# Reordering the end of the attention and the opening of the FFN on ScalarE, TensorE and VectorE

## What was changed

Three engines' lists are reordered; no instruction is added or dropped, but some are split up in another way (`project_out(2, 0, 4)` into 0 to 2 and 2 to 8, `project_out(3)` into 0 to 1 and 1 to 8), and the waits on B's parts are made by halves. Pair 7 is taken out of the loops of ScalarE and VectorE and written behind them.

```diff
# ScalarE
-            for j in range(PAIRS):
+            for j in range(PAIRS - 1):
                 exps(j)
                 if j >= 1:
                     pt_part(j - 1)
...
+            pt_part(PAIRS - 2)
+            o_part(PAIRS - 3)
+            exps(PAIRS - 1)
+            square(17)
             o_part(PAIRS - 2)
             pt_part(PAIRS - 1)
             o_part(PAIRS - 1)
-            square(17)
             a_weight(0)
             a_weight(1)
+            square(18)
...
             xt_part(B, 0)
             xt_part(B, 1)
-            square(18)
             square(19)
-            gate_exps(0)
             xt_part(B + 1, 0)
             xt_part(B + 1, 1)
+            gate_exps(0)
...
             b_weight(0)
+            b_weight(1)
             zt_part(0)
-            b_weight(1)
             gate_exps(1)
             zt_part(1)
# TensorE
             transpose_p(PAIRS - 1)
+            total(a_total, A_PIECES, a_totalled, (rotated, 7))
             project_out(0, 6, 7)
             project_out(1, 6, 7)
             weigh_v(PAIRS - 1)
-            total(a_total, A_PIECES, a_totalled, (rotated, 7))
-            project_out(2, 0, 4)
+            project_out(2, 0, 2)
             project_out(0, 7, 8)
             project_out(1, 7, 8)
-            project_out(2, 4, PAIRS)
+            project_out(2, 2, PAIRS)
...
                     pe.wait_ge(b_scaled, 1)
-                    pe.wait_ge(bw_high, 2)
...
+                    if (b, half) == (0, 0) and k % 2 == 0:
+                        pe.wait_ge(bw_high, k // 2 + 1)
...
-                pe.wait_ge(bw_low, 2)
...
+                    if (b, half) == (0, 0) and k % 2 == 0:
+                        pe.wait_ge(bw_low, k // 2 + 1)
...
             pe.wait_ge(a_scaled, 1)
+            project_out(3, 0, 1)
             transpose_xn(B)
-            project_out(3, 0, PAIRS)
+            project_out(3, 1, PAIRS)
# VectorE
-            for j in range(PAIRS):
+            for j in range(PAIRS - 1):
                 maxima(j)
...
+            maxima(PAIRS - 1)
+            weight_half(10, 1)
+            pt_part(PAIRS - 2)
+            o_part(PAIRS - 3)
+            weight_half(11, 0)
+            invert(PAIRS - 1)
             o_part(PAIRS - 2)
-            weight_half(4 + PAIRS - 1, 1)
+            weight_half(11, 1)
             pt_part(PAIRS - 1)
+            one_scale(A_, a_total, a_totalled, a_scaled, None, None, None)
             o_part(PAIRS - 1)
             residual(0, 0)
-            one_scale(A_, a_total, a_totalled, a_scaled, None, None, None)
             residual(0, 1)
             token_moments(B)
             layer_norm(B)
-            residual(1, 0)
             ab_weight(a_hi, a_lo, A_PIECES, A_, aw_high, aw_low, 0)
             xt_part(B, 0)
             xt_part(B, 1)
+            residual(1, 0)
             ab_weight(a_hi, a_lo, A_PIECES, A_, aw_high, aw_low, 1)
             residual(1, 1)
             token_moments(B + 1)
...
             layer_norm(B + 1)
             choose(0)
+            one_scale(B_, b_total, b_totalled, b_scaled, A_, u_ab, SCALING)
             xt_part(B + 1, 0)
             xt_part(B + 1, 1)
-            one_scale(B_, b_total, b_totalled, b_scaled, A_, u_ab, SCALING)
             gate_z(0)
+            ab_weight(b_hi, b_lo, B_PIECES, B_, bw_high, bw_low, 0)
+            zt_part(0)
             choose(1)
-            zt_part(0)
-            ab_weight(b_hi, b_lo, B_PIECES, B_, bw_high, bw_low, 0)
             gate_z(1)
             ab_weight(b_hi, b_lo, B_PIECES, B_, bw_high, bw_low, 1)
             zt_part(1)
```

More of the change, by code:

```diff
@@ L1520, in _ @@
             weight_half(3, 0)
-            for j in range(PAIRS):
+            for j in range(PAIRS - 1):
                 maxima(j)
-                if j + 1 < PAIRS:
-                    e_part(j + 1)
+                e_part(j + 1)
                 if j != 5:
@@ L1536, in _ @@
                     o_part(j - 2)
-                if j + 1 < PAIRS:
-                    rotate(j + 1)
-                    qk_part(j + 1)
+                rotate(j + 1)
+                qk_part(j + 1)
                 if j == 4:
```

## The program it belongs to

```python
h = tok(x, ...)                      # two convolutions, group norms and GELUs: (16, 128, 1024)
h = h + attn(layernorm(h), Wq, Wk, Wv, Wo)      # 16 heads of 64, 128 tokens a sample, rotary, causal
h = h + ffn(layernorm(h), A_w, B_w, Wq_w, keys)

def ffn(x):
    scores = (x @ Wq_w.T) @ keys.T               # 64 experts
    top_vals, top_idx = top_k(scores, 16)
    gate = scattered softmax(top_vals)           # 64 weights, 16 of them not zero
    z = (x @ A_w.T).reshape(..., 64, 8)          # 64 experts of rank 8
    return ((z * gate[..., None]).reshape(..., 512) @ B_w.T) * 2.0
```

## Where the time went without the edit

| | |
|---|---|
| time, median of 3 runs | 201.5 us (200.96 to 202.44) |
| the profiled execution's own time | 200.59 us |
| its span | 198.8 us (slowest core; 197.2 to 198.8) |
| TensorE matmuls busy | 183.5 us, 92% of the span |
| VectorE busy | 156.4 us, 79% |
| ScalarE busy | 131.7 us, 66% |
| TensorE's granted clock, 152 to 160 us / 163 to 166 us | 0.79 / 0.50 (1.00 is full) |
| the chain that ended last | TensorE 59%, VectorE 25%, ScalarE 8%, issue 4%, DMA 3% |

### Its profile

The page is one execution under the profiler, slowest core; times in us unless marked ns, Lnnn a source line. Parts: engine busy times, 40 slices in busy tenths (PEclk is TensorE's granted clock), DMA queues, the critical chain, the costliest instruction groups (busy, mean ns, idle before and its releaser), DMA issues.

```text
span 198.8 us, 3280 instructions; the slowest of 8 cores (197.2 to 198.8 us)
## 1 busy us (share of the span) xinstructions
PE 183.5 (92%) x1243; PEld 120.2 (60%) x1243; DVE 156.4 (79%) x327; ACT 131.7 (66%) x193; POOL 15.4 (8%) x30
## 2 busy tenths in 40 slices
PE   7779999999999999999999999998985939999894
PEld 2468887777444467868868778773442425564353
DVE  1689797689789998989889888898770379888952
ACT  4799295987979968968958976958514078128100
POOL 1000101021310000001211201202100010100000
PEclk9999999999999999999999999999998887999999
DMA  4999991000999899555606426000000000000022
GB/s 57 205 328 337 321 315 59 0 2 0 244 265 320 232 284 307 157 127 185 186 30 211 129 86 211 5 0 0 0 3 0 0 0 2 3 0 0 3 106 106
DMA packets 4831, 23.97 MB, mean 121 GB/s; under 512 B 768, under 2 KB 1408, under 8 KB 2256
## 3 DMA queue, kind: packets, MB, share of 16 engines
q1 hardware_dynamic: 4656, 23.54, 39.6%
q10 hardware_dynamic: 160, 0.23, 0.8%
HBM read 22.72 MB, written 1.05 MB: 120 GB/s over the span
## 4 chain that ended last, share of the span: by engine, by line
PE 59%; DVE 25%; ACT 8%; issue 4%; DMA 3%; ACTq 0%; POOL 0%; DVEq 0%
PE banks L704 27%; PE banks L730 6%; DVE kq L1272 4%; ACT prob L551 4%; PE banks L740 4%; PE banks L802 4%; PE banks L818 3%; PE banks L809 3%; DVE vo_lo L1272 3%; DMA xn<-token_w 3%; DVE mx L1383 2%; PE banks L783 2%; DVE qk_lo L1143 2%; DVE qk L1368 2%; PE banks L856 2%
## 5 line engine op out<-in xcount | busy, mean ns | idle before, releaser
L704 PE MATMUL banks<-xt_hi,kq 128*128 128x256 f16 x256 | 45.4, 273 | 0.0
L463 ACT ACTIVATE square_out<-raw 128x2048 bf16<-128x2048 f32 x20 | 38.1, 1907 | 0.4
L704 PE MATMUL banks<-xt_lo,kq 128*128 128x256 f16 x128 | 34.9, 273 | 0.0
L441 ACT ACTIVATE kq<-raw,scl 128x2048 f16<-128x2048 f32 x12 | 23.9, 2002 | 13.1 <-DVEq L1325 10.5
L1272 DVE SCALAR_TENSOR_TENSOR kq<-raw,scl,kq 128x1024 f16<-128x1024 f32 (+1 forms) x20 | 29.7, 1491 | 0.5 <-ACT kq L441 0.2
L704 PEld LDWEIGHTS banks<-xt_hi,kq 128*128 128x128 f16 x256 | 25.2, 98 | 5.7 <-issue 1.7
L551 ACT ACTIVATE prob<-banks,nb,unscale 128x128 f32<-128x128 f32 x32 | 14.2, 453 | 10.8 <-DVE nb L1386 10.8
L1272 DVE SCALAR_TENSOR_TENSOR vo_lo<-raw,scl,vo_hi 128x1024 f16<-128x1024 f32 (+1 forms) x14 | 19.8, 1429 | 0.0
L441 ACT ACTIVATE vo_hi<-raw,scl 128x2048 f16<-128x2048 f32 x8 | 15.8, 2005 | 2.0 <-DVEq L1325 2.0
L730 PE MATMUL banks<-split,cwh_dup 128*128 128x512 f32 (+1 forms) x63 | 14.7, 375 | 2.4 <-DVE split L1143 1.2
L704 PEld LDWEIGHTS banks<-xt_lo,kq 128*128 128x128 f16 x128 | 12.5, 98 | 3.6 <-issue 2.3
(11 more groups left out here) (175 smaller groups left out, 361.8 us busy)
## 6 DMA issues: line engine op xcount, KB each, us to landing
raw<-w_all SPq DMA_DIRECT2D x20, 1024.0 KB, 8.0
out<-raw SPq DMA_DIRECT2D x3, 256.0 KB, 2.3
cst<-const SPq DMA_DIRECT2D x1, 320.0 KB, 6.9
xs<-x SPq DMA_DIRECT2D x1, 259.2 KB, 5.1
xs<-x SPq DMA_DIRECT2D x2, 128.0 KB, 5.2
out<-raw SPq DMA_DIRECT2D x2, 128.0 KB, 1.9
xs<-x SPq DMA_DIRECT2D x1, 252.8 KB, 6.0
xn<-token_w ACTq DMA_DIRECT2D x1, 128.0 KB, 5.0
```

Of the source, the lines that this page charges most:

```text
L441: return act.activation(dst, src, ACT.Copy, **kw)
L463: act.activation(square_out[:, :], raw[piece % RING][:, :], ACT.Square, accum_out=sq[:, sq_col(piece):sq_col(piece) + 1]).then_inc(squared, 1)
L704: last = pe.matmul(o, l, r, start=first, stop=end)
```

## Expected

TensorE was taken to set the end after the last attention pair, with VectorE becoming the limit after the change. Gains of 8.6 and 0.5 us less 3 give about 6 us: 195.4 us, range 193.0 to 198.4.

## Measured

Change in run time: -3.7%.

| | before | after |
|---|---|---|
| time, median of 4 runs | 201.23 us | 193.91 us |
| ratio after to before, 95% interval | | 0.9629 [0.9543, 0.9714] |
| span of the profiled execution, slowest core | 198.8 us | 191.1 us |
| TensorE matmuls busy | 183.5 us | 179.5 us |
| VectorE busy | 156.4 us | 156.0 us |

The change saves 7.3 us, 5.8 to 9.2 by the interval.

A forecast was written before the change was run, and what follows sets the result against it.

The forecast's parts named there:

- The wait for the square: After the last attention pair, TensorE waits 2.4 us for ScalarE's square of the second A piece; the change removes this wait.
- The wait for the first layer norm: TensorE's second standstill after the last attention pair, 3.0 us for the first FFN layer norm; the change removes it.
- Two low stretches: Low granted clock after each wait: 1.7 us more in the output projection, about 1.5 us more after the second wait.
- About 3 us given back: Part of the gain is lost as VectorE becomes the limit, at the second transposes and the second expert scores.
- at the second transposes: TensorE, with about 14.5 us of work after the first residual, waits about 1.4 us for VectorE's second layer norm.
- ahead of the second expert scores: B scale chain now precedes the second token block's low parts, which these scores await: 1.2 to 1.7 us.
- An earlier first residual: VectorE's first residual, at 157.05 us before, comes some 6 us earlier, with two third-projection heads before the first's last pair.
- the A scale chain: A 1.2 us VectorE chain moved ahead, deducted from the 16.6 us between first residual and second layer norm.
- No gain if both new waits lower the clock: Strongest way to no gain: new waits lower the clock, 1.7 us each, and the reciprocal delays transposes; 201.5 to 202 us.
- a later reciprocal: In the no-gain case, the reciprocal put behind a weight half delays the last transposes; no separate size given.

## Afterwards

### Why the prediction was nearly right in its number, and wrong in its second wait

The main cause: the first residual on VectorE came earlier, and what follows it hangs on VectorE's list and not on TensorE's waits. From the start of the last O weight on ScalarE to the last result (the tail) the kernel took 59.6 us and takes 52.76. On core 0 of the kernel before, VectorE's list ran from the first residual to the low part of the last B piece, 31.6 us with 2.2 us of standing still, none of it directly for TensorE; TensorE's products that need this part took the last 7.1 us. In the changed kernel VectorE's list holds TensorE up only to the low parts of the second sample's tokens, 20.4 us behind the first residual; from there TensorE is busy for 17.32 of 17.35 us. With only the front of the change (pair end, square, A total, A scale, cut of the third projection) the kernel took 193.39 us against 201.38 before, and this tail 52.54 us; with only the rest of it, 201.3 us. The front part of the diff is worth all of the gain, and the rest costs 0.2 us of the tail on top of it.

| part of the 6.85 us | us | how measured |
|---|---|---|
| the wait of TensorE for the square of the second A piece | 2.15 | the square moved alone: 19.06 to 16.90 us up to the first residual, at full clock |
| the low clock, about once a core | 1.7 | dummy products in both waits: 59.6 to 57.87 us |
| the cut of the third projection, the early A total and the reordered pair end | 2.0 | 16.90 to 14.91 us up to the first residual, not tried apart; of these, six matmuls at 0.215 us put behind the first projection's last pair are 1.3 us, an estimate from their pace in the trace |
| the A scale chain moved ahead of the first residual | 1.2 | put back alone: 37.63 to 38.81 us behind the first residual |
| the order behind the first residual and the B part | -0.2 | the whole change against its front alone: 52.76 against 52.54 us |

Point by point:

- *The wait for the square, 2.4 us, goes.* It went, and it was worth 2.15 us with the clock left out.
- *The wait for the first layer norm, 3.0 us, is won as well.* This is the step that failed. The wait went, but it was worth nothing, since VectorE's list held what came behind it: TensorE had the wait because it was ahead of VectorE. The kernel before shows it on its core 0, where the clock had stayed up behind that wait: TensorE came to the second sample's normed tokens too early as well, and waited 0.5 us more (both waits in one row: total, times, longest).

  ```profile
  PE banks L783 <- DVE xn L1240: 3.5, 2, 3.0
  ```

  Three changed kernels show it too. With the order behind the first residual and in the B part changed alone, that wait fell from 3.0 to 2.2 us, and the time stayed (201.3 against 201.38 us), though there the B part could have taken back what was won. The clean case: with the front alone and the A scale chain put back, TensorE's longest wait for normed tokens was 1.7 us, and the stretch from the first residual to the last result took 38.81 us, as it did in the old order at full clock. And moving one VectorE chain of 1.2 us in or out of that stretch moved it by 1.18 us, whatever TensorE waited.
- *Two low stretches, 1.7 and 1.5 us.* The first was right on the cores that had it. The second was sized from one core on which both fell; that core lost 0.2 us by it. Each core lost 1.5 to 2.1 us in all, in front of the first residual, behind it, or some on either side.
- *About 3 us given back, 1.4 of it at the second transposes.* The prediction set VectorE's 15.4 us from the first residual to the second layer norm against TensorE's 14.5 us of work there; these differ by 0.9 us, not 1.4, unless the half microsecond is counted in which the normed tokens are made. The places and sizes of the new waits came true: 1.2 us at the second transposes (1.4 expected), 1.6 us ahead of the second expert scores (1.2 to 1.7 expected). As prices they were wrong, as was the gain that they were set against: with the B scale chain put back where it had been in the changed kernel, the 1.6 us wait vanished and the tail became only 0.47 us shorter, as a wait of 0.7 us for B's low part came instead.
- *An earlier first residual, some 6 us; the A scale chain, 1.2 us.* Both were seen, 5.8 and 1.2 us measured, but they stood as a consequence and as a deduction and were not the sum. As the sum they give 7.0 us for the most common core, next to the measured 6.85.
- *No gain if both new waits lower the clock, 201.5 to 202 us.* At 1.7 us each this makes 198.8 us; the rest was laid on a later reciprocal, for which the prediction had no price.

So 195.4 us was near 193.91 in part by luck: a wait that counts nothing was entered as won, at 4.5 us with its clock, and some 3 us of it were entered again as given back; the 1.5 us that were left over stood in for the shorter way to the first residual (1.3 us by the cut) and the A scale chain, which no term of the sum held.

The Trainium skill's Perfetto Trace Analysis, Optimization Strategies, says that the matmul engine should be kept as busy as possible, by speeding up the engines that block the critical path when it idles. The trace agrees only in that second half: TensorE idle for the square cost 2.15 us, TensorE idle for the layer norm (3.0 us) cost nothing in itself, since the work behind it was held by VectorE anyhow, and a chain moved out of VectorE's way gave 1.2 us.

The clock behind the waits: before, it was 0.50 in stretches behind the waits of 2.4 and 3.0 us, that is 1.2 of 2.4 GHz, and with dummy products in the waits it stayed at 1.00. The Trainium skill's TensorE: Matmul & The Clock Gate, What's actually happening, calls the low level the default, which activity releases; the trace agrees, with 0.50 behind the waits and 1.00 with the dummy products in them. The fear that the new waits of 1.2 and 1.6 us would lower it again did not come true in the profiled execution, with 0.998 to 1.000 on all cores. In two of the other three, cores 4 and 5 had 0.982 or 0.983 and took 193.0 to 193.3 us, where the profiled ones took 190.2 to 191.1; the times were 194.89 and 195.12 us against 192.89. No trace shows where their clock fell, so whether the new waits did it stays open.

### What to carry to other kernels

Where two engines wait for each other in turns, add up the list of the engine that is behind, from the last point where it really waited for the other engine, to the last thing that the other engine needs of it, and ask what makes that list start earlier or shorter; a wait of the engine that is ahead is worth something only where the other engine waits in its turn for what stands behind it. Here one line moved on ScalarE (the square, 3.5 us of the tail with the clock behind it), a new order of the last pair that brings VectorE's first input 2.0 us earlier, and a chain of seven tiny VectorE instructions moved out of that list (1.2 us) made up the gain. Before building the second half of a reorder, try the first half alone: here the second half cost 0.2 us of the tail.

### What the runs showed of the hardware

Behind the same wait in the same program the clock fell on some cores and not on others: in one execution of the kernel before, on cores 0 to 5 behind the 2.4 us wait and not on 6 and 7. In the profile of the rest of the change alone it fell there on cores 0, 3 and 4, and core 3 took 22.21 us up to the first residual where cores 1 and 2 took 19.06. A price of a low clock is thus best taken from all cores, not from the slowest.

On a second chip the kernel before takes 204.97 us, 3.6 more than on the first. There the granted clock stands, in stretches between 19 and 78 us, at neither of the levels seen behind the waits, but at 0.81. The rows are those of the kernel with the front of the change and the A scale chain put back, core 5: us, then busy us and instructions of PE, PEld, DVE, ACT and POOL, then the clock, the DMA share and GB/s. In the same stretches of the front of the change alone, on the first chip, it is 1.00; these two kernels differ only in VectorE's list behind 140 us.

```profile
24.00:25.00 1.00, 1.00 (x5) 0.84 (x4) 1.00 (x3) 1.00 (x2) 0.00 (x0) 0.81 0.98 320
...
67.00:68.00 1.00, 1.00 (x6) 0.47 (x5) 1.00 (x3) 1.00 (x2) 0.00 (x0) 1.00 0.84 156
```

The Trainium skill's TensorE: Matmul & The Clock Gate, Seeing it yourself, tells of a limiter that sets a whole die to 13/16 of the clock, 81.2%; the 0.81 of the second chip, seen on cores of both dies, agrees with it, and the first chip's 1.00 shows that the same work does not always meet it. Why the two chips differ, no run here shows.
